# Attention phase: normalization moved to ScalarE, mask added by TensorE, and the engines' turns in another order

**Profile.** How to read it: one execution, slowest core, us unless ns; L and a number is a source line. 1 busy time by engine, 2 the same in 40 slices (tenths; PEclk the granted TensorE clock), 3 DMA queues, 4 the chain that set the end, 5 groups by cost and what they waited for, 6 DMA issues and landing times. The chain is left out here.

```text
span 4717.8 us, 186469 instructions
## 1 busy us (share of the span) xinstructions
PE 3580.1 (76%) x74096; PEld 2591.6 (55%) x74097; DVE 2888.6 (61%) x8769; ACT 1632.5 (35%) x4452; POOL 1801.0 (38%) x2082
## 2 busy tenths in 40 slices
PE   6888888888888882688888888888857767776940
PEld 4665555665555661466556565555535555555840
DVE  5655566655566655667667667573327777775533
ACT  2444334443334440223233333222215555552210
POOL 2322222332222334645545455451114444441036
PEclk8888888888888885699999999998879999997975
DMA  2333333333333333455655655545431111112654
GB/s 79 106 118 123 111 112 105 104 115 125 114 110 108 104 106 109 128 180 150 179 167 162 183 168 163 159 145 144 142 86 43 44 44 42 43 44 87 192 156 148
DMA packets 686609, 559.85 MB, mean 119 GB/s; under 512 B 231680, under 2 KB 587136, under 8 KB 686464
## 3 DMA queue, kind: packets, MB, share of 16 engines
q1 hardware_dynamic: 674176, 524.76, 36.8%
q0 software_dynamic: 12288, 33.57, 2.2%
HBM read 295.47 MB, written 262.67 MB: 118 GB/s over the span
## 5 line engine op out<-in xcount | busy, mean ns | idle before, releaser
L534 PE MATMUL a_ps<-a_wqkvg,a_x1nT 128*128 128x512 f32 x1024 | 545.4, 694 | 0.0
L694 POOL TENSOR_TENSOR a_rnorm<-a_ss,minus_half 128x16 f32<-128x16 f32 x64 | 185.6, 2899 | 647.4 <-DVE a_ss L859 647.4
L1489 ACT ACTIVATE c_uu<-c_ps 128x128 f32<-128x128 f32 x512 | 141.3, 276 | 795.5 <-PE c_ps L1268 795.5
L534 PEld LDWEIGHTS a_ps<-a_wqkvg,a_x1nT 128*128 128x128 f32 x1024 | 225.5, 226 | 270.1 <-issue 270.1
L1570 POOL TENSOR_TENSOR c_decay<-c_far,c_to_end 128x384 f32<-128x384 f32 (+2 forms) x192 | 149.6, 805 | 446.9 <-DVE c_q_mix L1673 383.2
L1251 PE MATMUL c_ps<-c_uu,c_k_mix 32*32 32x64 f32 x12288 | 263.5, 235 | 64.1 <-ACT c_uu L1489 45.8
L687 POOL TENSOR_TENSOR a_rstd<-a_var,minus_half 128x2 f32<-128x2 f32 x64 | 44.6, 696 | 587.8 <-DVE a_var L744 587.8
L635 ACT ACTIVATE a_tanh<-a_ps 128x512 f32<-128x512 f32 x256 | 152.2, 595 | 318.0 <-PE a_ps L534 318.0
L1251 PEld LDWEIGHTS c_ps<-c_uu,c_k_mix 32*32 32x32 f32 x12288 | 173.6, 111 | 135.0 <-issue 134.9
L577 PE MATMUL a_ps<-a_pT,a_qk 128*128 128x256 f32 x1024 | 237.5, 385 | 0.0
L2120 ACT ACTIVATE d_probs<-d_probs,d_neg_max 128x128 f32<-128x128 f32 x512 | 198.5, 392 | 104.0 <-DVE d_neg_max L2223 104.0
(11 more groups left out here) (357 smaller groups left out, 9507.7 us busy)
## 6 DMA issues: line engine op xcount, KB each, us to landing
scratch_kqT<-a_kqT SPq DMA_DIRECT2D x128, 512.0 KB
c_kqT<-scratch_kqT SPq DMA_DIRECT2D x128, 512.0 KB, 4.1
scratch_vs<-a_vs SPq DMA_DIRECT2D x64, 512.0 KB
c_vs<-scratch_vs SPq DMA_DIRECT2D x128, 256.0 KB, 4.2
c_far<-scratch_reach SPq DMA_DIRECT2D x256, 96.0 KB, 2.3
e_tile_x<-scratch_sorted_x SPq DMA_DIRECT2D x160, 128.0 KB, 2.2
scratch_sorted_y<-e_tile_y SPq DMA_DIRECT2D x40, 512.0 KB, 3.0
scratch_gate<-a_gate SPq DMA_DIRECT2D x64, 256.0 KB
```

Source lines behind the costliest of these rows:

```text
L534: last = mm(ps[:, u, bank], x1nT[:, u, k], wqkvg[:, n, k], start=k == 0, stop=k == 1)
L694: chain.done(g.tensor_tensor(rnorm[:, u], ss[:, u], c["minus_half"][:, 0:2 * H], ALU.pow))
L1489: a.activation(uu[:, t, block_cols(k)].rearrange("p (g d) -> p g d", d=DK), solved[:, k], ACT.Copy).then_inc(uu_ready.sem, 1)
```

**Starting point.**

| what | value |
|---|---|
| median of 3 runs | 4736.17 us |
| time of the profiled execution | 4719.73 us |
| span of the profile | 4717.8 us |
| PE busy | 3580.1 us (76%) |
| DVE busy | 2888.6 us (61%) |
| ACT busy | 1632.5 us (35%) |
| POOL busy | 1801.0 us (38%) |
| 4000 to 4100 us, attention: PE, DVE, ACT, POOL busy | 70.93, 77.00, 53.95, 44.30 us |
| 4000 to 4100 us: granted clock of PE | 0.91 |

**Computes.**

```python
x = x + _L1_gnn_ref(_layernorm(x, axis=-1), adj, ...)
x = x + _L1_ffn_ref(_layernorm(x, axis=-1), ...)

def _L1_gnn_ref(h, adj, Wq, bq, Wk, bk, Wv, bv, Wo, bo):
    ...
    q = split_heads(h @ Wq.T + bq)
    k = split_heads(h @ Wk.T + bk)
    v = split_heads(h @ Wv.T + bv)
    scale = 1.0 / np.sqrt(D_HEAD)
    scores = jnp.einsum('bhqd,bhkd->bhqk', q, k) * scale
    mask = (adj == 0)[None, None, :, :]
    scores = jnp.where(mask, -jnp.inf, scores)
    attn = jax.nn.softmax(scores, axis=-1)
    out = jnp.einsum('bhqk,bhkd->bhqd', attn, v)
    out = out.transpose(0, 2, 1, 3).reshape(b, n, D_MODEL)
    return out @ Wo.T + bo

def _L1_ffn_ref(x, expert_sel, keys, values):
    ...
    sel = jax.nn.sigmoid(xt @ expert_sel.T)
    sel_val, sel_idx = jax.lax.top_k(sel, TOP_K)
    ...
```

**Change tried.** ScalarE normalizes the rows, one turn's step later than VectorE did, as `x * rstd + shift`; VectorE negates the mean and GpSimd multiplies it by the deviation for `shift`. TensorE writes the mask into PSUM ahead of the scores, as an identity of 32768 times a bf16 tile of -1e30 / 32768, and the scores accumulate on it; the scale goes into q. Maximum and exponentials read PSUM. GpSimd divides ahead of the deviations, TensorE projects the output behind the selection and the values last, VectorE takes the maximum first and adds the bias of the values last.

```diff
...
-            v.tensor_scalar(c["adj_off"][:], c["adj_f"][:], 0.0, OFF, ALU.is_equal, ALU.mult)
+            v.tensor_scalar(c["adj_off"][:], c["adj_f"][:], 0.0, OFF / BIG, ALU.is_equal, ALU.mult)
...
                     def score(s):
 
                         pe.wait_ge(qk_sb.sem, qk_sb.at(s, 1))
-                        pe.wait_ge(v_sb.sem, v_sb.at(s, 1))
+                        for r in range(4):
+                            mm(ps[:, r, 0:2 * P].rearrange("p (h k) -> p h k", h=2), c["big_ident"][:], c["adj_off"][:].unsqueeze(1).to_broadcast([P, 2, P]),
+                               start=True, stop=True, skip_group_check=True)
                         for h in range(H):
                             part = slice(D1 * (h % 4), D1 * (h % 4) + D1)
                             at = P * (h // 4)
-                            last = mm(ps[:, h % 4, at:at + P], qkT[part, 0, h // 4], qkT[part, 1, h // 4], start=True, stop=True)
+                            last = mm(ps[:, h % 4, at:at + P], qkT[part, 0, h // 4], qkT[part, 1, h // 4], start=False, stop=True,
+                                      skip_group_check=True)
                         last.then_inc(s_ps.sem, 1)
...
                     def turn(s, parity):
                         if has(s, 1):
                             score(s + 1)
+
+                            pe.wait_ge(v_sb.sem, v_sb.at(s + 1, 1))
                         if has(s, 0):
                             turn_probs(s, parity)
...
-                        if has(s, 1):
-
-                            pe.wait_ge(masked.sem, masked.at(s + 1, 1))
                         if has(s, -1):
                             select(s - 1)
-                        if has(s, 2):
-                            project_values(s + 2)
                         if has(s, 0):
                             project_out(s)
                         if has(s, 2):
                             project(s + 2)
+                            project_values(s + 2)
                         if has(s, -1):
                             ranks(s - 1)
...
                     def exponentials(s, side, heads):
                         for h in heads:
-                            last = a.activation(probs[:, side, h], probs[:, side, h], ACT.Exp, bias=neg_max[:, h:h + 1],
+                            at = 2 * (h % 4) + h // 4
+                            last = a.activation(probs[:, side, h], ps[:, h % 4, P * (h // 4):P * (h // 4) + P], ACT.Exp, bias=neg_max[:, at:at + 1],
                                                 accum_out=psum[:, h:h + 1])
                         return last
 
+                    def normalize(s, parity):
+                        act.wait_ge(rstd_ready.sem, rstd_ready.at(s + 3, 2))
+                        if has(s, 0) and has(s, -2):
+
+                            act.wait_ge(scattered[parity], scattered_of(s - 2, parity))
+                        both = []
+                        if has(s, 3):
+                            both.append((1, x[:, 1 - parity], xn[:]))
+                        if has(s, 0):
+                            both.append((0, acc[:, bass.ds(s, 1)].rearrange("p a d -> p (a d)"), x3n[:, parity]))
+                        hold(act)
+                        for n, src, dst in both:
+                            last = a.activation(dst, src, ACT.Identity, bias=shift[:, n:n + 1], scale=rstd[:, n:n + 1])
+                        last.then_inc(normed.sem, 1)
+
                     def turn(s, parity):
+                        if has(s, -1) or has(s, 2):
+                            normalize(s - 1, 1 - parity)
                         if has(s, 0):
                             for half in range(2):
...
                     def deviations(s, part):
+                        if not isinstance(s, int) or s > -3:
+
+                            pool.wait_ge(normed.sem, normed.at(s + 2, 1))
                         pool.wait_ge(var_ready.sem, var_ready.at(s + 3, 1))
                         g.tensor_tensor(rstd[:, part], var[:, part], c["minus_half"][:, part], ALU.pow).then_inc(rstd_ready.sem, 1)
+                        pool.wait_ge(rstd_ready.sem, rstd_ready.at(s + 3, 1))
+                        pool.wait_ge(mean_ready.sem, mean_ready.at(s + 3, 1))
+                        g.tensor_tensor(shift[:, part], mv[:, part, 0], rstd[:, part], ALU.mult).then_inc(rstd_ready.sem, 1)
...
+                        if has(s, 1):
+                            divide(s + 1, 1 - parity)
                         if has(s, 0) or has(s, 3):
                             deviations(s, slice(0 if has(s, 0) else 1, 2 if has(s, 3) else 1))
-                        if has(s, 1):
-                            divide(s + 1, 1 - parity)
...
-                    def mask_scores(s, side):
+                    def largest_scores(s):
                         dve.wait_ge(s_ps.sem, s_ps.at(s, 1))
-                        for r in range(4):
-                            last = v.scalar_tensor_tensor(probs[:, side, r:H:4], ps[:, r, 0:2 * P].rearrange("p (h k) -> p h k", h=2),
-                                                          SCALE, c["adj_off"][:].unsqueeze(1).to_broadcast([P, 2, P]), ALU.mult, ALU.add)
-                        last.then_inc(masked.sem, 1)
-                        dve.wait_ge(masked.sem, masked.at(s, 1))
-                        v.tensor_reduce(neg_max[:], probs[:, side], AX.X, ALU.max, negate=True).then_inc(s_ready.sem, 1)
+                        v.tensor_reduce(neg_max[:].rearrange("p (r h) -> p r h", h=2), ps[:, 0:4, 0:2 * P].rearrange("p r (h k) -> p r h k", h=2),
+                                        AX.X, ALU.max, negate=True).then_inc(s_ready.sem, 1)
...
                         v.tensor_scalar(var[:, part], mv[:, part, 1], LN_EPS, None, ALU.add).then_inc(var_ready.sem, 1)
+                        v.tensor_scalar(mv[:, part, 0], mv[:, part, 0], -1.0, None, ALU.mult).then_inc(mean_ready.sem, 1)
+
+                    def turn(s, parity):
+                        if has(s, 1):
+                            largest_scores(s + 1)
+                        if has(s, -2):
+                            settle(s - 2, parity)
+                        if has(s, -1):
+                            route(s - 1)
                         if has(s, 1):
                             reciprocals(s + 1)
-                        dve.wait_ge(rstd_ready.sem, rstd_ready.at(s + 3, 1))
-                        if has(s, 0) and has(s, -2):
-
-                            dve.wait_ge(scattered.sem, scattered.at(s - 2, 2))
-                        hold(dve)
-                        for n, src, dst in both:
-                            last = v.tensor_scalar(dst, src, mv[:, n, 0:1], rstd[:, n:n + 1], ALU.subtract, ALU.mult)
-                        last.then_inc(normed.sem, 1)
-
-                    def turn(s, parity):
-                        if has(s, -2):
-                            settle(s - 2, parity)
-                        if has(s, 1):
-                            mask_scores(s + 1, 1 - parity)
-                        if has(s, 2):
-                            add_bias(s + 2, parity)
-                        if has(s, -1):
-                            route(s - 1)
                         if has(s, 0):
                             add_residual(s)
                         if has(s, 0) or has(s, 3):
-                            layernorms(s, parity)
+                            moments(s, parity)
+                        if has(s, 2):
+                            add_bias(s + 2, parity)
...
```

More of the change, by code:

```diff
@@ L128, in constants @@
         "adj_neg": sb("adj_neg", [P, P]),
-        "adj_off": sb("adj_off", [P, P]),
+        "adj_off": sb("adj_off", [P, P], BF16),
         "adj_i": sb("adj_i", [P, P], I32),
@@ L1882, in phase_experts @@
             rstd = sb("d_rstd", [P, 2])
+            shift = sb("d_shift", [P, 2])
             xn = sb("d_xn", [P, D])
@@ L1907, in phase_experts @@
             w_in = attention.enter_context(nc.semaphore("d_w_in"))
+            bias_ready = attention.enter_context(nc.semaphore("d_bias_ready"))
             zeros_made = attention.enter_context(nc.semaphore("d_zeros_made"))
@@ L1912, in phase_experts @@
             var_ready = count("var_ready", 1)
-            rstd_ready = count("rstd_ready", 1)
+            mean_ready = count("mean_ready", 1)
+            rstd_ready = count("rstd_ready", 2)
             normed = count("normed", 1)
@@ L1921, in phase_experts @@
             s_ps = count("s_ps", 1)
-            masked = count("masked", 1)
             s_ready = count("s_ready", 1)
@@ L1937, in phase_experts @@
             settled = count("settled", 1)
-            scattered = count("scattered", 2, 16)
+            scattered = [attention.enter_context(nc.semaphore("d_scattered%d" % n)) for n in range(2)]
             stats_step = count("stats_step", 1)
@@ L1946, in has, with scattered_of @@
                 return not isinstance(s, int) or 0 <= s + ahead < NB
+            def scattered_of(s, side):
```

(69 more changed lines are left out.)

**Outcome.** Change in run time: -2.6%.

The kernel with the change takes 4613.65 us (median of 4 runs, 4604.68 to 4626.64) against 4740.26 us before (median of 4 runs): a ratio of 0.9735, 95% interval 0.9711 to 0.9759. The profiled execution took 4604.68 us, its span 4602.9 us.

A forecast was written before the change was run, and what follows sets the result against it. VectorE's serial order was taken to bound turns of 12.0 us. A new loop summed to about 10.4 us, so some 1.6 us go, over 66 turns 105 us: 4736 - 105 gives about 4630 us, between 4575 and 4700 us.

The forecast's parts named there:

- VectorE's order bounds a turn: Attention phase before the change: VectorE's steps run one behind the other and set turns of 11.92 to 12.04 us.
- taking 3.8 us from VectorE: VectorE's turn: four mask passes of 0.415 us and two normalizations of about 1.1 us leave it.
- the new loop: Attention turn after the change, from one block's end of exponentials through division, normalization, copies and exponentials: about 10.4 us.
- deviations now come behind the division: GpSimd's new order in the attention turn, given as the reason a new loop sets the turn, about 10.4 us.
- the shift: GpSimd's second small product in the new loop, priced by its neighbour; power and shift together 2 x 0.72 us.
- The three copies: Three 512-wide copies in the new loop, behind the normalization: 1.8 us.
- Eight exponentials and two small copies: End of the new loop: eight exponentials at about 0.39 us each, 3.1 us, and two smaller copies, 0.55 us.
- Normalizing was put at 0.8 us: ScalarE's two normalizations at the start of its turn, an estimated 0.4 us each, 0.8 us in the new loop.
- a way to a slower kernel: GpSimd's two small products and ScalarE's turn begin late, TensorE's projections wait: 12.5 us a turn, 4770 us; slower 0.09.

**Why the prediction came out as it did.**

The gain was forecast as 105 us and is 127 us by the medians (4740.26 less 4613.65); the time lies inside the range. The main cause of the gain is a shorter loop of one turn, and it takes the moves and the order together. In turns in which TensorE's clock stays full, the turn goes from 11.98 us to 11.16 us with the two moves alone (mask to TensorE, normalization to ScalarE), and to 9.66 us with the new order on top. Turns in which the clock falls are longer, so that the mean turn goes from 12.02 us to 10.02 us: 2.0 us in 63 turns, some 125 us.

- The prediction said that VectorE's order bounds a turn before the change. The runs bear it out: turns took 11.98 us with TensorE at full clock and 12.05 us with it at 0.85, so TensorE did not set them, and with the mask alone taken off VectorE a turn at full clock went to 11.22 us.
- That taking 3.8 us from VectorE opens the way was right, and by itself it brought nothing: with both moves and the old order the kernel took 4733.11 us, a ratio of 0.9991 (0.9975 to 1.0006). In the old order VectorE adds the values' bias ahead of its routing, and without the mask it reaches that step early and waits for TensorE's projection (3.53 us in a turn read from the trace). GpSimd's division of the probabilities, behind the deviations (the variance to the power -1/2), then holds up the transposes, TensorE idles, its granted clock falls, VectorE's wait grows to 5.19 us in the mean, and 29 of 54 turns take 12.88 us.
- Part of the 3.8 us was waiting. Normalizing the two blocks took VectorE 956 and 1124 ns beside GpSimd's division, and 412 and 407 ns with the new order alone, where the division runs at another time: 1.26 us of waiting. The Trainium skill says in "SBUF — State Buffer", section "Who interferes with whom", that VectorE and GpSimd share a pair of ports, and that where both want it one instruction holds it to its end and the other blocks. The trace agrees with it, 1124 against 407 ns for the same instruction.
- The order was treated as the thing that makes the new loop longer ("deviations now come behind the division") and got no gain of its own. It is the larger part at full clock, 1.50 of the 2.32 us. With the division put back behind the deviations the kernel took 4656.45 us (0.9822), with the values' projection and bias put back ahead of the routing 4664.58 us (0.9839), against 0.9735 for the whole change; at full clock these cost 0.71 and 1.14 us a turn. In the new order the division runs beside VectorE's residual and moments (means and variances of the rows) and ends with them (3804.81 and 3804.83 us in one turn), so it is nearly free there. The new order without the moves made the kernel slower: 4784.27 us, 1.0089, with no turn at full clock.
- The step of the prediction that failed is the new loop, in its path and in its size. It was summed to 10.4 us from the end of one block's exponentials to the end of the next, with the routing left out. But routing comes last: in each of the 54 turns VectorE goes from it to the reciprocal without idling, and the exponentials have ended 0.13 to 0.80 us before. Putting off the routing, by the values' projection and bias ahead of it, lengthened the turn by 1.14 us. In the turn that the timeline shows, the steps that were summed take 9.46 us (3802.35 to 3811.81), and the reciprocal, 0.14 us behind the exponentials at the start of the turn, comes 0.68 us behind them at its end: 10.00 us. That 10.4 us lay so near to the 10.02 us of the mean turn is in part luck, as terms that were too large made up for what was left out.
- The sizes of that sum: the shift was put at 0.72 us after its neighbour, the power of the same shape, and takes 0.196 us. The three copies were put at 1.8 us and add 1.45 us behind the normalization, since they overlap by their ends. Eight exponentials and two small copies were put at 3.65 us and add 3.2 us; an exponential, now out of PSUM, starts every 0.34 us where one out of SBUF started every 0.385 us. Normalizing was put at 0.8 us and takes 1.1 us (0.60 and 0.58, overlapping).
- The sum had no term for TensorE's clock. The 22 turns that are not all at full clock take 10.53 us, and put 0.36 us on the mean turn (10.02 less 9.66). Whether filling TensorE's idle time would give this back in the whole change was not run.
- The prediction named a way to a slower kernel: small products that come late and hold back TensorE's projections. It did occur, in part and elsewhere: with both moves in the old order, where they stand ahead of the division, TensorE waited for the division, and the gain was lost there.

What the clock does was shown by one kernel: both moves in the old order, with twelve small matmuls added to each turn where TensorE idled, took 4693.08 us against 4741.52 us of before (0.9894), where the same kernel without them was level with before. Its granted clock was 1.00 in place of 0.85 and every turn took 11.18 us. The Trainium skill tells in "TensorE: Matmul & The Clock Gate", section "A second HAM failure mode: psum-queue depth-cycling", of a kernel in which short idle times between groups of matmuls make the clock go back and forth between its two levels; the trace agrees with it, with an idle stretch of 1.40 us ahead of the matmuls that slowed down.

What stays open: two more steps of VectorE's order changed and were not run by themselves, the maximum, now ahead of the settling of rows, and the reciprocal, now ahead of the residual and the moments. The two undone steps cost 0.0087 and 0.0104, and 0.0256 lie between both moves in the old order and the whole change, of which 0.0097 came back when TensorE's idle time was filled in the old order. How the gain divides between the two steps, the other two exchanges and the clock was not split.

**What to carry to other kernels.**

When an engine in a software pipeline is relieved, look at what it waits for next in its fixed order: work that nobody needs soon (the bias of values for a later block) must not stand ahead of work that the loop needs (the routing), and a long step (the division) belongs beside another strand that takes as long. Where two strands meet, sum up both before one is called the loop: here the one left out of the sum came last. Judge a move and an order together: here neither paid alone, and together they took 2.65% off.

Read turns at each level of TensorE's clock apart. A kernel whose mean is unchanged can have a shorter loop and a lower clock, and a few idle-filling matmuls tell the two apart.

A duration read while another engine contends with it is not the work that a move takes away, and a small operation is not priced by its neighbour's shape alone.

**What the runs showed of the hardware that was not expected.**

- GpSimd's power on 128x2 elements takes 721 ns, its product of the same shape 196 ns.
- With both moves in the old order TensorE's granted clock was 0.74 in a turn in which it had waited 1.40 us and then 0.34 us for GpSimd's division, and 1.00 in the turns on either side. Adding 12 matmuls a turn raised the granted clock of 500 us from 0.85 to 1.00.
- In the whole change small VectorE operations beside GpSimd's work are stretched too: the addition that makes the variance took 0.43 us while the division ran, against 0.17 us in the kernel with the division put back, where it did not; a cast of two columns took 0.74 us beside GpSimd's addition to the residual and 0.15 us in the turns in which that addition came earlier.
